# Mixed heads turned by transposes, the mixing's column halves alternated, and one product for values and centred input

**Profiler page.** One profiled execution on the slowest core, in us unless ns is written; L12 is line 12 of the kernel. 1 busy time (PEld: TensorE's weight loads), 2 busy tenths in 40 slices (PEclk: granted clock), 3 DMA queues, 4 the chain that ended last, 5 costly groups with the idle time before them and its releaser, 6 DMA issues.

```text
span 122.6 us, 2299 instructions
## 1 busy us (share of the span) xinstructions
PE 110.0 (90%) x890; PEld 72.7 (59%) x890; DVE 84.3 (69%) x181; ACT 62.8 (51%) x123; POOL 20.7 (17%) x46
## 2 busy tenths in 40 slices
PE   5978988899999999999599999799999999999920
PEld 2335537377776764877287888577888866232510
DVE  0001416697999597569887763469689997998981
ACT  4004466865332257635686348567476656247340
POOL 7400035000000000000013002154002340048400
PEclk9999999999999999999999999999999999999998
DMA  4999980000000000000000000000000000000003
GB/s 143 392 391 429 421 360 19 0 0 0 5 0 0 0 8 0 3 0 5 0 0 0 0 5 0 0 5 0 0 0 0 0 0 3 0 0 5 0 0 86
DMA packets 2682, 6.99 MB, mean 57 GB/s; under 512 B 1264, under 2 KB 1392, under 8 KB 2544
## 3 DMA queue, kind: packets, MB, share of 16 engines
q1 hardware_dynamic: 2128, 6.72, 13.9%
q10 hardware_dynamic: 544, 0.13, 0.5%
HBM read 6.59 MB, written 0.26 MB: 56 GB/s over the span
## 4 chain that ended last, share of the span: by engine, by line
PE 59%; DVE 19%; ACT 6%; DMA 5%; issue 4%; POOL 2%; SPq 1%; ACTq 0%; DVEq 0%
PE PS L649 7%; PE PS L650 7%; DMA shared_x<-x_dram 5%; PE PS L657 4%; PE PS L318 3%; PE PS L328 3%; PE PS L534 3%; PE PS L520 3%; PE PS L382 3%; DVE top L1137 2%; DVE shifted L1139 2%; PE PS L392 2%; PE PS L357 2%; PE PS L368 2%; PE PS L293 2%
## 5 line engine op out<-in xcount | busy, mean ns | idle before, releaser
L649 PE MATMUL PS<-xf,up_hi 128*128 128x512 f32 x44 | 17.8, 404 | 0.0
L650 PE MATMUL PS<-xf,up_lo 128*128 128x512 f32 x44 | 17.3, 394 | 0.0
L1331 DVE TENSOR_TENSOR shared_h<-PS,shared_f 128x512 f32<-128x512 f32 x22 | 14.9, 683 | 2.7 <-ACT shared_f L909 2.2
L909 ACT ACTIVATE shared_f<-PS 128x512 f32<-128x512 f32 x22 | 13.0, 596 | 6.3 <-PE PS L650 6.3
L1137 DVE TENSOR_REDUCE top<-PS 128x8 f32<-128x512 f32 x12 | 8.3, 688 | 3.7 <-PE PS L357 1.8
L649 PEld LDWEIGHTS PS<-xf,up_hi 128*128 128x128 f32 x44 | 8.3, 188 | 2.2 <-DVE shared_h L1331 0.2
L737 ACT ACT_TABLE_LOAD x7 | 9.0, 1283 | 0.8 <-PEq L1546 0.7
L650 PEld LDWEIGHTS PS<-xf,up_lo 128*128 128x128 f32 x44 | 8.3, 188 | 1.8
L989 POOL TENSOR_TENSOR qf<-shared_f 128x256 f32<-128x256 f32 x2 | 1.5, 728 | 44.1 <-DVE shared_f L1266 44.1
L808 ACT ACTIVATE probs<-PS 128x512 f32<-128x512 f32 x8 | 4.8, 597 | 7.9 <-PE PS L368 7.8
L285 PE MATMUL PS<-idle_bf 128*128 128x512 bf16 (+1 forms) x22 | 7.5, 446 | 1.3 <-POOL idle_bf L946 1.3
(11 more groups left out here) (194 smaller groups left out, 212.6 us busy)
## 6 DMA issues: line engine op xcount, KB each, us to landing
shared_x<-x_dram SPq DMA_DIRECT2D x3, 576.0 KB, 4.3
shared_x<-x_dram SPq DMA_DIRECT2D x3, 512.0 KB, 8.1
up_w<-pack_d_dram SPq DMA_DIRECT2D x1, 1408.0 KB, 12.4
pack_c_sb<-pack_c_dram SPq DMA_DIRECT2D x1, 796.5 KB, 13.2
pack_b_sb<-pack_b_dram SPq DMA_DIRECT2D x1, 455.0 KB, 9.4
down_w<-pack_e_dram SPq DMA_DIRECT2D x1, 352.0 KB, 13.5
pack_a_sb<-pack_a_dram SPq DMA_DIRECT2D x1, 162.0 KB, 6.6
out_dram<-normed SPq DMA_DIRECT2D x2, 64.0 KB, 1.8
```

The source lines that it names most:

```text
L649: mm(up, up_hi[:, at:at + P], moving, start=True, stop=False)
L650: mm(up, up_lo[:, at:at + P], moving, start=False, stop=True).then_inc(sem("up_mm"), 1)
L909: f(gate[:, n % UPBUF, :], PS[:, UP_BANKS[n % UPBUF][0], :], ACT.Silu).then_inc(sem("gated"), 1)
L1331: v.tensor_tensor(hh[:, ch, :, g * HC:(g + 1) * HC], PS[:, UP_BANKS[n % UPBUF][1], :].rearrange("q (s c) -> q s c", s=2), gate[:, n % UPBU ...
```

**Starting point.**

| | before |
|---|---|
| median of 3 runs | 124.4 us (123.87 to 124.7) |
| profiled execution | 124.77 us, span 122.6 us |
| TensorE (PE) busy | 110.0 us, 90% |
| VectorE (DVE) busy | 84.3 us, 69% |
| ScalarE (ACT) busy | 62.8 us, 51% |
| GpSimd (POOL) busy | 20.7 us, 17% |
| chain that ended last, by engine | PE 59%, DVE 19%, ACT 6%, DMA 5% |
| granted TensorE clock, mean | 0.996 |

**Computes.**

```python
# tokeniser
h = layer_norm(patches @ conv_w.T + conv_b) + sinusoidal_pe      # 16 x 64 x 64
identity = h
h = ffn(h)                                     # 64 -> 256 -> 64, gelu
h = windowed_attention(h) + identity           # first attention: 8 heads of 8, window 64
h = ffn(h) + h                                 # the same weights
# second attention: one head of 64, with a bias by distance
h = layernorm(h + softmax(Q @ K.T / 8 + bias) @ V)
# third attention and experts
y = rmsnorm(h, ln1_w)
q, k, v = y @ wq.T, y @ wk.T, y @ wv.T         # 4 heads of 16, 2 key/value heads, rope
x = h + causal_attention(q, k, v) @ wo.T
flat = rmsnorm(x, ln2_w)
# 8 experts of hidden size 170, two per token
out = sum_e weight[e] * ((silu(flat @ w1[e].T) * (flat @ w3[e].T)) @ w2[e].T)
return layernorm(h + (x + out))
```

**Modification.** The second product of a window pair in the first attention takes the neighbouring window (w ^ s), so that the mixed tokens of one 128-column block stand such that one 128x128 transpose turns them; the mixing's inner loop alternates between the two halves of output partitions, and each half of `mixed_to_features` is two transposes. The third attention's mixing puts its tokens in the same order. In the second attention one product of 256 columns gives the values and the centred input. The layer norm's root goes from ScalarE to a power on GpSimd, its scaling and the centring of the down weights go later into VectorE's program, the key and query products of the third attention start for the first half before the second half is turned, and ScalarE loads its table for the exponential between the two halves. One idle matmul goes, and the product of the projection with the value bias comes later. Two renamed semaphores are left out below.

```diff
@@ -63,7 +63,7 @@
 PACK_A = dict(ident=P, conv_b=1, centring=P, pos=N, ln_w=1, ln_b=1, ln2=1)
 PACK_B = dict(ff1=FF, ff1_b=2, ff2=2 * D, ff2_b=1, wq=P, wk=P, wv=P, proj=P, bq=2, bk=1, bv=1, bp=1,
               slot_mask=SLOTS, group_mask=2)
-PACK_C = dict(aq=P, ak=P, av=P, abq=1, abk=1, abv=D, beta=2, cosines=2 * N,
+PACK_C = dict(aq=P, ak=P, av=P, centring=P, abq=1, abk=1, abv=D, beta=2, cosines=2 * N,
               fq=P, fq_turned=P, fk=P, fk_turned=P, fv=2 * FKV * FHD, fo=P, router=NE, rope_cos=N, rope_sin=N,
               causal=2 * N, fhead_mask=FH // 2, rank=NE, ln1=1, pick=2 * NE, pick_rest=2 * RESTS * PER_REST)
 PACK_D = dict(up=2 * CH * P)
@@ -218,6 +218,12 @@
             n = CONSTS.index(value)
             return consts[:, n:n + 1]
+        values_and_centring = Cp[:, columns(PACK_C, "av").start:columns(PACK_C, "centring").stop]
+
+        def two_products(g, k):
+
+            return PS[:, 4 * g + 2, :].rearrange("q (u k c) -> q u k c", u=2, k=2)[:, :, k]
+
         def tiles(t):
             return t[:, :].rearrange("q (t d) -> q t d", d=D)
@@ -354,8 +360,8 @@
                     pe.wait_ge(sem("att1_shifted"), w - 1)
                 for s in range(2):
                     r = slice(HALF * s, HALF * s + HALF)
-                    t = mm(PS[:, SCORE_BANKS[w % 2] + s, 0:HC], q_groups[r, w].rearrange("q h n -> q (h n)"),
-                           k_slots[r, w].rearrange("q h n -> q (h n)"), start=True, stop=True)
+                    t = mm(PS[:, SCORE_BANKS[w % 2] + s, 0:HC], q_groups[r, w ^ s].rearrange("q h n -> q (h n)"),
+                           k_slots[r, w ^ s].rearrange("q h n -> q (h n)"), start=True, stop=True)
                 t.then_inc(sem("att1_scores"), 1)
             def turn1(w):
@@ -374,22 +380,20 @@
                     pe.wait_ge(sem("v1_dve"), w // 4 + 1)
                 pe.wait_ge(sem("att1_probs"), w + 1)
                 wide = 2 * (HD + 1)
-                for s in range(2):
-                    r = slice(HALF * s, HALF * s + HALF)
-                    for ch in range(4):
-                        at = ((w % 4) * 4 + ch) * wide
+                for ch in range(4):
+                    for s in range(2):
+                        of, to = w ^ s, HALF * ((w ^ s) % 2)
+                        at = ((w % 4 // 2 * 2 + s) * 4 + ch) * wide
                         col = (2 * s + ch % 2) * P + (ch // 2) * HALF
-                        t = mm(PS[r, 4 + w // 4, at:at + wide], probs[:, w % 2, col:col + HALF],
-                               vo[:, w % 2, (w // 2) * 2 + s, ch].rearrange("q e d -> q (e d)"), start=True, stop=True)
+                        t = mm(PS[to:to + HALF, 4 + w // 4, at:at + wide], probs[:, w % 2, col:col + HALF],
+                               vo[:, of % 2, (w // 2) * 2 + s, ch].rearrange("q e d -> q (e d)"), start=True, stop=True)
                 t.then_inc(sem("att1_mixed"), 1)
             def mixed_to_features(name, bank, g):
                 pe.wait_ge(sem(name + "_divided"), g + 1)
-                for w in range(4 * g, 4 * g + 4):
-                    for s in range(2):
-                        r = slice(HALF * s, HALF * s + HALF)
-                        t = mm(PS[r, bank, (w % 4) * N:(w % 4 + 1) * N], on[r, w, :], ident[r, r], start=True, stop=True)
+                for k in range(2):
+                    t = tp(PS[:, bank, k * P:(k + 1) * P], s2[:, (2 * g + k) * P:(2 * g + k + 1) * P], ident)
                 t.then_inc(sem(name + "_back"), 1)
             def project1(g):
@@ -412,10 +416,9 @@
             turn_embedding(0)
             conv_products(1, 2)
             pe.wait_ge(sem("pack_b_loaded"), 16)
-            mm(PS[:, 2, 0:1], b("proj"), b("bv"), start=True, stop=True).then_inc(sem("proj_bv"), 1)
             ffn_up("ffn1", h0, (0, 2), 0)
             centre_embedding(1)
-            stay_awake(1, 3, 256)
+            mm(PS[:, 2, 0:1], b("proj"), b("bv"), start=True, stop=True).then_inc(sem("proj_bv"), 1)
             ffn_down("ffn1", 0, FFN1_BANKS[0])
             stay_awake(1, 3)
             queries_keys1(0)
@@ -477,11 +480,11 @@
                         t = mm(PS[r, 4 * g, (w % 4) * N:(w % 4 + 1) * N], q2[r, w * N:(w + 1) * N],
                                k2[r, w * N:(w + 1) * N], start=False, stop=True, skip_group_check=True)
                 t.then_inc(sem("att2_scores"), 1)
-            def turn_h3(g):
+            def values2(g):
                 for u in (2 * g, 2 * g + 1):
-                    t = mm(PS[:, 4 * g + 3, (u % 2) * P:(u % 2 + 1) * P], h3[:, u * P:(u + 1) * P], a("centring"),
+                    t = mm(PS[:, 4 * g + 2, (u % 2) * HC:(u % 2 + 1) * HC], h3[:, u * P:(u + 1) * P], values_and_centring,
                            start=True, stop=True)
-                t.then_inc(sem("h3_turned"), 1)
+                t.then_inc(sem("v2_mm"), 1)
             def mix2(g):
                 pe.wait_ge(sem("v2_ready"), g + 1)
@@ -491,36 +494,38 @@
                         for p in range(2):
                             r = slice(HALF * p, HALF * p + HALF)
                             at = ((u % 2) * 2 + s) * (D + 1)
-                            t = mm(PS[r, 4 * g + 2, at:at + D + 1], p2[r, u, s * HALF:(s + 1) * HALF],
+                            t = mm(PS[r, 4 * g + 3, at:at + D + 1], p2[r, u, s * HALF:(s + 1) * HALF],
                                    v2[r, 2 * u + s, :], start=True, stop=True)
                 t.then_inc(sem("att2_mixed"), 1)
             turn2(0)
             pe.wait_ge(sem("v2_centred"), 2)
-            values(h3, c("av"), D, 2, 0).then_inc(sem("v2_mm"), 1)
+            values2(0)
             turn2(1)
-            values(h3, c("av"), D, 6, 1).then_inc(sem("v2_mm"), 1)
+            values2(1)
             mix2(0)
-            turn_h3(0)
             mix2(1)
-            turn_h3(1)
             stay_awake(6, 1)
-            for g in range(2):
+            def turn_h4(g):
                 pe.wait_ge(sem("h4n_ready"), g + 1)
                 for u in (2 * g, 2 * g + 1):
                     t = tp(PS[:, 4 * g, (u % 2) * P:(u % 2 + 1) * P], h4n[:, u * P:(u + 1) * P], ident)
                 t.then_inc(sem("h4_turned"), 1)
-            for g in range(2):
+            def turned_pair(g, pair):
                 pe.wait_ge(sem("h4f_ready"), g + 1)
-                cols = slice(g * HC, (g + 1) * HC)
-                for n, name in enumerate(("fk", "fk_turned", "fq", "fq_turned")):
-                    t = mm(PS[:, 1 + 4 * g + n // 2, (n % 2) * HC:(n % 2 + 1) * HC], c(name), h4f[:, cols],
-                           start=True, stop=True)
-                    if n % 2:
-                        t.then_inc(sem("qk3_mm"), 1)
+                for n, name in enumerate(pair):
+                    t = mm(PS[:, 1 + 4 * g + (pair[0] == "fq"), n * HC:(n + 1) * HC], c(name), half(h4f, g), start=True, stop=True)
+                t.then_inc(sem("qk3_mm"), 1)
+
+            turn_h4(0)
+            turned_pair(0, ("fk", "fk_turned"))
+            turn_h4(1)
+            turned_pair(0, ("fq", "fq_turned"))
+            turned_pair(1, ("fk", "fk_turned"))
+            turned_pair(1, ("fq", "fq_turned"))
             def scores3(g, hg):
@@ -550,18 +555,20 @@
                     pe.wait_ge(sem("v3_ready"), g + 1)
                 pe.wait_ge(sem("att3_probs"), i + 1)
                 wide = 2 * (FHD + 1)
-                for w in range(4 * g, 4 * g + 4):
+                for k in range(2):
                     for s in range(2):
-                        r = slice(HALF * s, HALF * s + HALF)
-                        at = ((w % 4) * FKV + ch) * wide
-                        t = mm(PS[r, 3 + 4 * g, at:at + wide],
-                               probs[:, i % 2, (w % 4) * P + s * HALF:(w % 4) * P + (s + 1) * HALF],
-                               vo3[:, w % 2, (w // 2) * 2 + s, ch].rearrange("q e d -> q (e d)"), start=True, stop=True)
+                        for p in range(2):
+                            of, w = 2 * k + p, 4 * g + 2 * k + p
+                            at = ((2 * k + s) * FKV + ch) * wide
+                            t = mm(PS[HALF * p:HALF * p + HALF, 3 + 4 * g, at:at + wide],
+                                   probs[:, i % 2, of * P + s * HALF:of * P + (s + 1) * HALF],
+                                   vo3[:, p, (w // 2) * 2 + s, ch].rearrange("q e d -> q (e d)"), start=True, stop=True)
                 t.then_inc(sem("att3_mixed"), 1)
             def open3(g):
+                pe.wait_ge(sem("h4_ready"), g + 1)
                 mm(PS[:, 4 * g, 0:HC], ident, half(h4, g), start=True, stop=True, skip_group_check=True)
             pe.wait_ge(sem("masks_made"), 2)
@@ -839,13 +846,12 @@
                 act.wait_ge(sem("ln1_sq_sum"), g + 1)
                 f(std_rms[:, at], sq_sums[:, at], ACT.Sqrt, scale=(1.0 + EPS_RMS) / D, bias=const(EPS_RMS * EPS))\
                     .then_inc(sem("rms1_std"), 1)
-            roots("ln1", std, 1.0 / D, EPS)
-
             for g in range(2):
```

(34 more changed lines are left out.)

**Outcome.** The kernel now needs 1.5% less time.

| | before | after |
|---|---|---|
| median | 124.33 us (123.87 to 124.7, 4 runs) | 123.06 us (121.85 to 125.47, 4 runs) |
| ratio after / before | | 0.9847, 95% interval 0.9804 to 0.989 |
| profiled execution | 124.77 us, span 122.6 us | 122.71 us, span 120.9 us |
| PE / DVE / ACT / POOL busy | 110.0 / 84.3 / 62.8 / 20.7 us | 108.2 / 84.6 / 62.3 / 22.5 us |
| granted TensorE clock, mean | 0.996 | 0.979 |

The change makes the kernel faster by 1.5%, 1.9 us of 124.4 (0.0153 x 124.4). One of the four executions after took 125.47 us, at a mean granted clock of 0.955, and is not in the ratio.

A forecast was written before the change was run, and what follows sets the result against it. TensorE was taken to bound the kernel, busy 90% of the span, except mid first attention, where VectorE's reduce and subtract do; 0.3 + 0.4 + 0.6 + 0.5 + 0.1 + 0.4 + 0.5 - 0.15 = 2.65, so 121.7 us, between 120.6 and 123.0.

The forecast's parts named there:

- Alternation: First attention's mixing: alternating column halves cuts a window from 0.84 to about 0.54 us; 0.4 for the loop, 0.3 for each of two windows behind.
- The bias product moved: Before the first attention: a bias-vector matmul, 0.31 us on the chain, moves behind the first FFN products, giving 0.3.
- Transposes for 64x64 products: Turning mixed heads: 16 passes (0.61 us) become two true transposes (about 0.3 in a row); 0.5 each in first and third attention.
- The new order between second and third attention: Behind the second attention: ScalarE's copy starts behind two roots that go, products no longer wait for the second half; 0.4 gained.
- two square roots that leave ScalarE: Behind the second attention: ScalarE's copy, at 60.28, stands behind two square roots that go; part of the 0.4 gain.
- the second turn: First attention: one of two turns of mixed heads by transposes, forecast to give 0.5 us together.
- the third attention from its first mixing on: Third attention: two turns by transposes give 0.5; the centring put into it costs 0.1 or 0.2, 0.15 in the sum.

**Why the prediction was nearly right, and what it left out.**

The forecast was 2.65 us faster, 121.7, between 120.6 and 123.0. Measured are 1.9 us by the ratio of 0.9847, which is 122.5 us and inside that range; the median of 123.06 lies just above it. Direction, path and most of the terms were right. What the forecast left out is the clock: every term was priced at the full clock, and the sum had no term for what TensorE's clock does when TensorE, freed of work, waits more for the others. Half clock in one stretch cost 0.7 us in the changed kernel's trace, and that is the missing part.

- **The clock, left out of the sum: the main cause of the missing part.** In the changed kernel's profiled execution TensorE waits for VectorE in the last windows of the first attention, from 34 to 40 us (busy 4.76 us of 6, before 5.78), and behind that the granted clock is 0.50 until about 44 us. The two projections there took 1.10 and 1.22 us instead of 0.70. With idle products (matmuls whose results nobody uses) in TensorE's waits and nothing else changed, the clock stayed at 1.00, and the time fell from 123.06 to 121.56 us, in ratios to the kernel before from 0.9847 to 0.9771, which is 0.9 us. The two intervals overlap a little (0.9804 to 0.989 and 0.9725 to 0.9817), but the traces show the place: from the first centring products, early in the kernel, to the experts' up products the kernel takes 70.03 us before, 68.22 changed, and 67.49 with the idle products, and those 0.73 us all lie between the first attention's last mixing and the second attention (7.61 and 6.85 us). Idle products behind the first attention in the kernel before, whose mean clock was 0.996, gave nothing (ratio 1.0001). The Trainium skill, "TensorE: Matmul & The Clock Gate", Part 1, says that the low clock is the default and that activity releases it, with two levels; the traces agree on the levels, with 0.50 and 1.00 and mixtures only in stretches that hold a change.
- **Where the clock falls differs.** In the changed kernel with the mixing's old order (four products to one column half, then four to the other) it fell at 58 to 62 us, where 16 passes of key and query products took 5.19 us instead of 3.72, and executions of that kernel lie 1.1 to 1.7 us apart (122.47 and 122.60 at mean clocks near 0.994, 123.65 and 124.17 near 0.982). With idle products behind its first attention the clock stayed at 1.00 in the trace, and the up products started 1.70 us earlier. So the waits behind the second attention matter too, not the shorter mixing alone. The mean clock does not tell the time by itself: two executions of the changed kernel at 0.985 and 0.984 took 121.85 and 123.4 us. Which wait does it in which execution stays open.
- **Alternation, forecast 1.0 us: right.** A mixing takes 0.58 us instead of 0.83, 36 ns for a pass instead of 52 (forecast: 33). With the old order put back alone the last mixing ends 0.88 us later, both traces being at full clock until about there. It is not eight times 0.25, because VectorE's reduce and subtract bound the second half of the loop, as the forecast had it. With idle products outside the loop as well, the kernel with the old order took 0.9 us more than the one with alternation (ratio 0.9844 against 0.9771; the intervals overlap a little). Without any, the times of the two cannot be told apart (123.06 and 123.13 us), since both lose time to the clock.
- **The bias product moved, forecast 0.3: right.** From the first centring products to the query products of the first attention the kernel took 8.37 us before (10.13 to 18.50) and takes 8.06 after (10.23 to 18.29).
- **Transposes for 64x64 products, forecast 1.0 for four turns: right in size for each, partly hidden.** A turn at full clock takes 0.37 to 0.44 us instead of 0.61 to 0.70. Behind the first attention's second turn, in the kernel with the idle products, the chain no longer runs through TensorE but through VectorE's split of the expert weights (0.92 us of it on the chain), so the stretch from the last mixing to the second attention is only 0.15 us shorter than before (6.85 against 7.00). The transposes were not run alone.
- **The new order between second and third attention, forecast 0.4: too much.** The key and query products do start 0.58 us earlier, but with the old order put back alone in the kernel with the idle products the up products start 0.26 us later by the trace, and the ratio is the same (0.977 against 0.9771), because VectorE's rotary products and GpSimd's second sum, 0.73 us, then hold the scores. The forecast named two square roots that leave ScalarE as a part of this gain. They stayed away from ScalarE in that run too, and yet the products started 4.67 us after the second attention's first reciprocal, against 4.73 before the change; so the order gave the gain, and whether it would have without the roots' leaving was not run.

With the clock kept up, the whole change is worth a ratio of 0.9771, 2.85 us of 124.5, and 2.54 us by the traces (70.03 to 67.49), against the 2.65 of the sum. That the sum is so close is in part luck, since terms that were too large (the second turn, the new order) and one that was too small (the third attention from its first mixing on, 9.21 us instead of 9.82 where 0.35 was forecast) nearly cancel. What parts the forecast from the measured time is, within these intervals, the price of the clock.

**What to carry to other kernels.**

When a change takes work from TensorE and leaves it waiting for another engine, look at the granted clock of the stretches behind the new waits, and price those stretches at half clock as one of the cases. Idle products in the new waits may then be worth more than they cost, as long as they fill waits: in the changed kernel's loop they delayed the last mixing by 0.03 us, but in the loop with the longer mixing, where TensorE waited less, the kernel took 2.0 us more than with the shorter one. And two variants compared while the clock falls in either can look alike although one is 0.9 us better: compare them at the same clock, stage by stage from a point that both reach alike.

**What was unexpected of the hardware.**

- TensorE's busy time in a stretch did not tell by itself whether the clock would fall: from 34 to 40 us it was busy 4.76 us of 6 in the changed kernel and half clock followed, while from 58 to 62 us it was busy 2.61 us of 4 in the kernel before, and the clock was 1.00 there and behind it.
- GpSimd's power over 128x8 elements took 1.67 us, over 128x4 it took 1.03; the first lies beside the chain here, the second on it. Two lines of the timeline after:

```profile
59.26 1.67 POOL L996 TENSOR_TENSOR rstd<-std,minus_half 128x8 f32<-128x8 f32 x1
...
74.66 1.03 POOL L1006 TENSOR_TENSOR rstd_rms<-std_rms,minus_half 128x4 f32<-128x4 f32 x1
```
